# Softmax sums of one attention taken at the end of its slot, and sums and numerators of another from one pass over the exponentials

## The edit

In the front slot, `act_halves` is split: the copy of the sums (`act_sums`) moves to the end of the block's own slot on ScalarE, that of the numerators stays after the next slot's first exponential. `dve_sums` moves to the end of VectorE's slot, and `pe_turn_sums` to the end of TensorE's slot, between the two output products of the block before, into bank 3. The inversion comes first in VectorE's next slot, writes its inverses beside the sums in the same bank, and the message is made ahead of the first maximum instead of after it. The inverses are spread at step 3 instead of 5, into the other bank, the message product comes at step 5 instead of 7, and the first values product at 7 instead of 8. The normalisation of x for block b + 3 moves from step 6 to the end.

In the back slot, the products with the matrix of ones are gone. The values carry ones in their free columns, the two halves of a block go to two banks, and the sums take the way of the front: two copies on ScalarE and two sums on VectorE, four transposes, two small reciprocals and a copy, four transposes, and the message. The merge product comes after the next score of the last attention instead of before it. The table `ones2` and its load are gone.

```diff
...
@@ -243,6 +243,10 @@
     def q_bank(b):
 
         return 2 + b if not symbolic(b) and b < 2 else A
+
+    def sums_bank(b):
+
+        return 3 if has_after(b, 1) else PV[1]
 
     def tail_bank(b, part):
 
@@ -351,34 +355,39 @@
                 pe.wait_ge(neg_done, 2)
         if j >= 2:
             pe.wait_ge(exp_done, b * J + j - 1)
+        elif j == 1 and has_before(b, 1):
+            pe.wait_ge(rden_done, b)
         nc.tensor.matmul(ps[:, 2 + j % 2, :], KB[:, p, g, h * P:(h + 1) * P], Q[:, p, g, :], start=True, stop=True).then_inc(t_ready, 1)
 
     def pe_messages(pe, b, p, h):
         pe.wait_ge(exp_done, b * J + 4 * h + 4)
         if h == 0:
             pe.wait_ge(ve_ready, b + 1)
-            pe.wait_ge(msg_done, 2 * b)
+            pe.wait_ge(num_done, b)
             if not symbolic(b) and b == 0:
                 pe.wait_ge(ve_ones, 4)
                 pe.wait_ge(kl_done, 4)
         elif h == 2:
-            pe.wait_ge(halves_done, 2 * b)
+            pe.wait_ge(msg_done, 2 * b)
         for g in range(4):
             last = nc.tensor.matmul(ps[32 * g:32 * g + 32, PV[h // 2], :], VE[:, p, g, h, :], s.PT[:, (4 * h + g) % DEPTH, :], start=(h % 2 == 0), stop=(h % 2 == 1))
         last.then_inc(pv_done, 1)
 
     def pe_turn_sums(pe, b):
         pe.wait_ge(swapped_done, b + 1)
+        if has_after(b, 1):
+            pe.wait_ge(exp_done, (b + 1) * J)
+        else:
+            pe.wait_ge(halves_done, 2 * b + 2)
+        for c in range(4):
+            last = nc.tensor.transpose(ps[:, sums_bank(b), c * P:(c + 1) * P], s.dens[:, c * P:(c + 1) * P], s.ident)
+        last.then_inc(sums_turned, 1)
+
+    def pe_spread(pe, b):
+        pe.wait_ge(rden_done, b + 1)
         pe.wait_ge(halves_done, 2 * b + 2)
         for c in range(4):
-            last = nc.tensor.transpose(ps[:, PV[1], c * P:(c + 1) * P], s.dens[:, c * P:(c + 1) * P], s.ident)
-        last.then_inc(sums_turned, 1)
-
-    def pe_spread(pe, b):
-        pe.wait_ge(rden_done, b + 1)
-        pe.wait_ge(num_done, b + 1)
-        for c in range(4):
-            last = nc.tensor.transpose(ps[:, PV[0], c * P:(c + 1) * P], s.rrep[:, c * P:(c + 1) * P], s.ident)
+            last = nc.tensor.transpose(ps[:, PV[1], c * P:(c + 1) * P], s.rrep[:, c * P:(c + 1) * P], s.ident)
         last.then_inc(spread_done, 1)
 
     def pe_mlp_x(pe, b, h):
@@ -448,11 +457,13 @@
         act.wait_ge(max_turned, b + 1)
         nc.scalar.activation(Q[96:128, p, :, :], ps[96:128, A, :].unsqueeze(1).broadcast_to([32, 4, 512]), ACT.Copy).then_inc(max_rows, 1)
 
-    def act_halves(act, b):
+    def act_sums(act, b):
         act.wait_ge(pv_done, (b + 1) * HL)
         act.wait_ge(const_in, CONST)
         act.wait_ge(sums_turned, b)
         nc.scalar.activation(s.dens[:, :], ps[:, PV[1], :], ACT.Identity, scale=s.low_rows).then_inc(halves_done, 1)
+
+    def act_numerators(act, b):
         act.wait_ge(msg_done, 2 * b)
         nc.scalar.activation(s.num[:, :], ps[:, PV[1], :], ACT.Identity, scale=s.high_rows).then_inc(halves_done, 1)
 
@@ -509,22 +520,23 @@
             dve.wait_ge(hi_done, b + 1)
             nc.vector.tensor_tensor(s.m8[:, :, :, 1, 0:HL], s.mx[:, :, :, 0:HL], s.m8[:, :, :, 0, 0:HL], ALU.subtract).then_inc(max_split, 1)
 
-    def dve_normalise(dve, b):
+    def dve_sums(dve, b):
         dve.wait_ge(halves_done, 2 * b + 1)
         nc.vector.scalar_tensor_tensor(s.dens[:, :], ps[:, PV[0], :], s.high_rows, s.dens[:, :], ALU.mult, ALU.add).then_inc(swapped_done, 1)
-        dve.wait_ge(halves_done, 2 * b + 2)
-        nc.vector.scalar_tensor_tensor(s.num[:, :], ps[:, PV[0], :], s.low_rows, s.num[:, :], ALU.mult, ALU.add).then_inc(num_done, 1)
 
     def dve_invert(dve, b):
         dve.wait_ge(sums_turned, b + 1)
-        dve.wait_ge(num_done, b + 1)
-        sums = ps[:, PV[1], :].rearrange("p (n s t e) -> p n s t e", s=2, t=2, e=8)[:, :, :, :, 0]
-        inverses = ps[:, PV[0], 0:64].rearrange("p (n s t) -> p n s t", s=2, t=2)
+        sums, inverses = (ps[:, sums_bank(b), :].rearrange("p (n s t e) -> p n s t e", s=2, t=2, e=8)[:, :, :, :, e] for e in range(2))
         for half in range(2):
             nc.vector.reciprocal(inverses[:, :, half, :], sums[:, :, 1 - half, :]).then_inc(inverted, 1)
         dve.wait_ge(inverted, 2 * b + 2)
         dve.wait_ge(spread_done, b)
-        nc.vector.tensor_copy(s.rrep[:, :].rearrange("p (n d) -> p n d", d=8), ps[:, PV[0], 0:64].unsqueeze(2).broadcast_to([P, 64, 8])).then_inc(rden_done, 1)
+        nc.vector.tensor_copy(s.rrep[:, :].rearrange("p (n d) -> p n d", d=8),
+                              ps[:, sums_bank(b), :].rearrange("p (n e) -> p n e", e=8)[:, :, 1].unsqueeze(2).broadcast_to([P, 64, 8])).then_inc(rden_done, 1)
+
+    def dve_numerators(dve, b):
+        dve.wait_ge(halves_done, 2 * b + 2)
+        nc.vector.scalar_tensor_tensor(s.num[:, :], ps[:, PV[0], :], s.low_rows, s.num[:, :], ALU.mult, ALU.add).then_inc(num_done, 1)
 
     def dve_message(dve, b):
         dve.wait_ge(spread_done, b + 1)
@@ -532,7 +544,7 @@
         dve.wait_ge(h_ready, 2 * b)
         for half in range(2):
             part = slice(256 * half, 256 * half + 256)
-            nc.vector.tensor_tensor(s.msg[:, part], ps[:, PV[0], part], s.num[:, part], ALU.mult).then_inc(msg_done, 1)
+            nc.vector.tensor_tensor(s.msg[:, part], ps[:, PV[1], part], s.num[:, part], ALU.mult).then_inc(msg_done, 1)
 
     def dve_add(dve, b):
         dve.wait_ge(o_ready, b + 1)
@@ -712,12 +724,10 @@
                     elif j == 2 and tail:
                         pe_mlp_x(pe, b - 1, 0)
                     elif j == 3 and tail:
-                        pe_turn_sums(pe, b - 1)
+                        pe_spread(pe, b - 1)
                     elif j == 5 and tail:
-                        pe_spread(pe, b - 1)
-                    elif j == 7 and tail:
                         pe_mlp_message(pe, b - 1, 0)
-                    elif j == 8:
+                    elif j == 7:
                         pe_messages(pe, b, p, 0)
                     elif j == 9 and tail:
                         pe_mlp_x(pe, b - 1, 1)
@@ -733,8 +743,10 @@
                 if next_scores:
                     pe_max_turn(pe, b + 1)
                     if tail:
-                        for h in range(2):
-                            pe_mlp_out(pe, b - 1, h)
+                        pe_mlp_out(pe, b - 1, 0)
+                    pe_turn_sums(pe, b)
+                    if tail:
+                        pe_mlp_out(pe, b - 1, 1)
                 else:
                     ffn.pe_turn(pe, 5)
             for b in range(NB):
@@ -772,7 +784,7 @@
                 for j in range(J):
                     act_exp(act, b, j)
                     if j == 0 and has_before(b, 1):
-                        act_halves(act, b - 1)
+                        act_numerators(act, b - 1)
                     if not has_before(b, 1):
                         if j in (4, 5):
                             act_keys_rest(act, j - 4)
@@ -783,16 +795,17 @@
                             ffn.act_take(act, (j - 7) // 2)
                     if j == 3 and has_after(b, 2):
                         act_queries(act, b + 2, p)
-                    elif j == 8 and has_before(b, 1):
+                    elif j == 6 and has_before(b, 1):
                         act_relu(act, b - 1, 0)
                     elif j == 11 and has_before(b, 1):
                         act_relu(act, b - 1, 1)
                 side.act(act, b, p, (0, 1, 2))
+                act_sums(act, b)
                 if has_after(b, 1):
                     act_max_rows(act, b + 1, 1 - p)
             for b in range(NB):
                 slot(b, b % 2)
-            act_halves(act, NB - 1)
+            act_numerators(act, NB - 1)
             ffn.act_sign(act, 0, 0, 0)
             ffn.act_take(act, 5)
             ffn.act_high(act, 0, 0, 0)
@@ -830,10 +843,6 @@
                 fe.late_after_write(b, p)
                 for k in range(5):
                     ffn.dve_normalise(dve, k)
-                    if k == 1:
-                        dve_invert(dve, b - 1)
-                    if k == 1:
-                        dve_message(dve, b - 1)
                     if k:
                         ffn.dve_split(dve, k - 1)
                 side.all(dve)
@@ -847,24 +856,23 @@
                 ffn.dve_split(dve, 5)
 
             def slot(b, p):
+                if has_before(b, 1):
+                    dve_invert(dve, b - 1)
+                else:
+                    dve_moments(dve, 3, NB)
                 if has_before(b, 2):
                     dve_add(dve, b - 2)
-                if has_before(b, 1):
-                    dve_normalise(dve, b - 1)
-                else:
-                    dve_moments(dve, 3, NB)
                 fe.late_waits(dve, b, res_done)
                 fe.late_stats(b, p)
+                if has_before(b, 1):
+                    dve_numerators(dve, b - 1)
+                    dve_message(dve, b - 1)
```

(151 more changed lines are left out.)

## The computation

```python
def _layernorm(x, axis=-1, eps=1e-05):
    m = jnp.mean(x, axis=axis, keepdims=True)
    v = jnp.var(x, axis=axis, keepdims=True)
    return (x - m) / jnp.sqrt(v + eps)

def _L0_xattn_ref(x, source, ...):          # b = 8, D = 128, N = 512, H = 16, K = 128, DH = 8
    q = conv1(x, to_q_w, to_q_b)
    k = conv1(source, to_k_w, to_k_b)
    v = k
    k = jnp.einsum('bdm,mk->bdk', k, proj_k)
    v = jnp.einsum('bdm,mk->bdk', v, proj_k)
    qh = q.reshape(b, DH, H, N)
    kh = k.reshape(b, DH, H, K)
    vh = v.reshape(b, DH, H, K)
    scores = jnp.einsum('bdhn,bdhk->bhnk', qh, kh) / DH ** 0.5
    prob = jax.nn.softmax(scores, axis=-1)
    msg = jnp.einsum('bhnk,bdhk->bdhn', prob, vh).reshape(b, D, N)
    msg = conv1(msg, merge_w, merge_b)
    h = jnp.concatenate([x, msg], axis=1)
    h = conv1(h, mlp_w1, mlp_b1)
    ...                                     # batch norm with given moments
    h = jax.nn.relu(h)
    return conv1(h, mlp_w2, mlp_b2)

def _L2_xattn_ref(query, key, value, Wq, Wk, Wv, Wo):   # 32 heads of 16, 8 heads of keys and values
    ...
    k = jnp.repeat(k, rep, axis=1)
    v = jnp.repeat(v, rep, axis=1)
    scale = HEAD_DIM ** (-0.5)
    scores = jnp.einsum('bhqd,bhkd->bhqk', q, k) * scale
    probs = jax.nn.softmax(scores, axis=-1)
    out = jnp.einsum('bhqk,bhkd->bhqd', probs, v)
    out = out.transpose(0, 2, 1, 3).reshape(b, sq, DIM)
    return out @ Wo

x = x + _L0_xattn_ref(_layernorm(x), ctx_4096, ...)
x = x + _L0_ffn_ref(_layernorm(x), ...)
x = x + _L1_xattn_ref(_layernorm(x), ctx_4096, ...)
x = x + _L1_ffn_ref(_layernorm(x), ...)
x = x + _L2_xattn_ref(_layernorm(x), ctx_4096, ctx_4096, ...)
x = x + _L2_ffn_ref(_layernorm(x), ...)
x = x + _L3_xattn_ref(_layernorm(x), ctx_4096)
x = x + _L3_ffn_ref(_layernorm(x), ...)
```

## The kernel as it stood

| | |
|---|---|
| median of 3 runs | 881.51 us (880.76 to 886.53) |
| the profiled execution: its own time, its span | 880.68 us, 878.6 us |
| TensorE busy | 803.5 us (91%) |
| VectorE busy | 584.0 us (66%) |
| ScalarE busy | 347.4 us (40%) |
| GpSimd busy | 236.5 us (27%) |
| one front slot (from one `dens` sum on VectorE, 115.61 us, to the next, 139.38 us) | 23.8 us |
| one back slot (from one first reciprocal, 732.06 us, to the next, 760.69 us) | 28.6 us |
| TensorE busy from 110 to 135 us (front) | 22.32 of 25 us |
| TensorE busy from 752 to 779 us (back) | 26.42 of 27 us |

### Its profile

The page is one execution under the profiler, slowest core; times in us unless marked ns, Lnnn a source line. Parts: engine busy times, 40 slices in busy tenths (PEclk is TensorE's granted clock), DMA queues, the critical chain, the costliest instruction groups (busy, mean ns, idle before and its releaser), DMA issues. The chain is left out here.

```text
span 878.6 us, 11390 instructions
## 1 busy us (share of the span) xinstructions
PE 803.5 (91%) x3830; PEld 534.4 (61%) x3830; DVE 584.0 (66%) x1049; ACT 347.4 (40%) x594; POOL 236.5 (27%) x301
## 2 busy tenths in 40 slices
PE   7779989888799999998999999998888999999987
PEld 6534444444478888886887446865745666565545
DVE  4756676666658888887455804687557676777553
ACT  2556766777441222224331343321333333333410
POOL 3445445550222222211220012113112323231221
PEclk9989999999899999999999999999989999999999
DMA  7774445512032222214230940002431011110000
GB/s 223 249 226 167 174 172 179 179 37 96 0 104 96 96 95 95 95 49 170 94 96 24 362 172 1 1 1 66 109 92 37 19 31 49 50 27 22 13 13 24
DMA packets 34165, 83.55 MB, mean 95 GB/s; under 512 B 7298, under 2 KB 13188, under 8 KB 31012
## 3 DMA queue, kind: packets, MB, share of 16 engines
q1 hardware_dynamic: 31216, 79.28, 27.4%
q10 hardware_dynamic: 2900, 3.66, 1.4%
HBM read 65.47 MB, written 2.10 MB: 77 GB/s over the span
## 5 line engine op out<-in xcount | busy, mean ns | idle before, releaser
L504 DVE TENSOR_REDUCE mx<-ps 128x4 f32<-128x512 f32 x128 | 84.0, 686 | 29.7 <-PE ps L333 29.0
L925 POOL TENSOR_TENSOR RW<-RW,RB 128x1024 f32<-128x1024 f32 (+1 forms) x28 | 53.3, 1905 | 182.5 <-DMA RB<-in_base 170.4
L445 ACT ACTIVATE PT<-ps 128x512 f32<-128x512 f32 x128 | 73.1, 600 | 47.8 <-PE ps L354 46.2
L979 ACT ACTIVATE WH<-RB 128x1024 fp32r<-128x1024 f32 (+1 forms) x28 | 23.7, 847 | 146.5 <-DVE RB L993 107.3
L354 PE MATMUL ps<-Q,KB 128*128 128x512 f32 x128 | 66.0, 529 | 5.4 <-ACT Q L449 2.8
L333 PE MATMUL ps<-KB,Q 96*128 96x512 f32 x128 | 54.7, 443 | 15.7 <-DVE mx L504 11.8
L1024 PE MATMUL ps<-XH,WH 128*128 128x512 f32 x208 | 64.7, 392 | 0.0
L1024 PE MATMUL ps<-XH,WLO 128*128 128x512 f32 x208 | 64.1, 389 | 0.0
L1024 PE MATMUL ps<-XLO,WH 128*128 128x512 f32 x208 | 64.1, 389 | 0.0
L2101 POOL TENSOR_TENSOR be_var<-be_mv,eps 128x1 f32<-128x1 f32 x40 | 7.8, 195 | 205.4 <-DVE be_mv L1986 205.3
L999 DVE TENSOR_TENSOR WLO<-RB,WH 128x1024 fp32r<-128x1024 f32 (+1 forms) x28 | 31.4, 1122 | 45.8 <-ACT WH L979 45.8
(11 more groups left out here) (341 smaller groups left out, 1813.6 us busy)
## 6 DMA issues: line engine op xcount, KB each, us to landing
SW<-in_w SPq DMA_DIRECT2D x7, 1536.0 KB, 6.6
SB<-in_base SPq DMA_DIRECT2D x7, 1536.0 KB, 10.7
Q<-QH SPq DMA_DIRECT2D x120, 64.0 KB, 2.0
RW<-in_w SPq DMA_DIRECT2D x14, 512.0 KB, 3.6
RB<-in_base SPq DMA_DIRECT2D x14, 512.0 KB, 4.5
Q<-QL SPq DMA_DIRECT2D x60, 64.0 KB, 2.0
RW<-in_w SPq DMA_DIRECT2D x14, 256.0 KB, 2.9
RB<-in_base SPq DMA_DIRECT2D x14, 256.0 KB, 3.2
```

The costliest lines, as they stand in the source:

```text
L445: nc.scalar.activation(s.PT[:, j % DEPTH, :], ps[:, 2 + j % 2, :], ACT.Exp, scale=SCALE).then_inc(exp_done, 1)
L504: nc.vector.tensor_reduce(s.mx[:, q, g, 0:HL], ps[:, j % 2, :].rearrange("p (h k) -> p h k", h=HL), AX.X, ALU.max).then_inc(s_taken, 1)
L925: self.nc.gpsimd.tensor_tensor(part(s.RW, first, p), part(s.RW, first, p), part(s.RB, first, p), ALU.subtract).then_inc(self.diff_done, 1)
L979: self.nc.scalar.activation(part(s.WH, first, p), part(s.RB, first, p), ACT.Copy).then_inc(self.whi_done, 1)
```

## Timing with the edit

New time over old: 0.9951, so close to no change.

With the change the kernel takes 877.75 us (median of 20 runs, 873.89 to 885.44) beside 882.4 us of the kernel before (20 runs, 876.57 to 889.88): a ratio of 0.9951, with a 95% interval of 0.993 to 0.9972. It is faster by 0.5%, a little over 4 us. One execution further down, of the kernel with the turn inside the next slot (896.0 us), fell in a slower state of the chip and is left out of that kernel's time. The profiled execution of after took 884.2 us by its own time, with a span of 882.2 us, well above its kernel's median, so spans of the two profiles aren't compared here, only stretches inside them.

The account below looks back on a forecast made before the run. The prediction took TensorE to bound both stretches. From 881.5 us it subtracted 2 us for the back and 3.5 us for the front, giving 876 us, range 868 to 882 us, with a 0.70 chance of a change within 1%.

Parts of the forecast that it names:

- TensorE bounds both stretches: Front and back: TensorE is busy 22.32 of 25 us and 26.42 of 27 us, so other engines count only when it waits.
- The front gains 0.5 us a slot: First attention: shorter TensorE waits for spread inverses and maxima, no work removed; 0.5 us a slot, 3 to 4 us in all.
- the spread inverses: Front: TensorE waits 2.6 us for them in six slots; with the inversion early, this wait goes.
- half of 0.9 us for the maxima: Front: TensorE waits 5.6 us for maxima in six slots; with the message ahead of them, about half goes.
- the turn of the sums: Front, end of the slot: the turn may wait 0.2 us.
- The back gains 0.7 us of TensorE's work in a slot: Grouped attention: ones products (1.76 us) go, eight transposes (about 1.0 us) come; near 6 us over eight slots, 1 to 3 kept.
- the forecast wait at the spreading of the inverses: Back, full slots: most of the longer chain hides behind the dense products, leaving a wait of about 0.4 us.
- For the end: Back, slots without dense products, at the start and the end: 1 to 2 us of waiting each.
- The other side: Strongest counter-case: ScalarE's copies and transposes waiting for five handovers cost 1.5 us per back slot, ending at 884 us.

## Review

### Why the prediction was right in its total, and wrong in its terms

The prediction was 876 us, 868 to 882, and a change within 1%; 877.75 us was measured, 0.5% faster. Three terms make the outcome: the gain in the front, the first attention; a loss there in one slot; and the back, the grouped attention. None came out as forecast. The main cause of the gain is the front's order: a steady slot of the first attention fell from 23.8 to 22.0 us. Most of it was lost again in one slot of 30.0 us, where one VectorE instruction waited out one of GpSimd. The rest of the change, in the grouped attention, is worth nothing that could be measured. That the time fell in the range is luck: without the loss, which wasn't foreseen, the kernel took 867.8 us, just below the range.

- *TensorE bounds both stretches, and only its own order and its waits count.* The runs agree. VectorE's long reciprocals went from the back, 27.8 us of its busy time in the kernel before (16 of 1738 ns), and with the back's part alone the kernel took 882.81 us beside 882.94.

- *The front gains 0.5 us a slot, 3 to 4 us in all.* This is the term that was mis-sized: a steady slot gained 1.8 us. The forecast counted the named waits of TensorE, 0.4 us a slot for the spread inverses and half of 0.9 us for the maxima, and charged the turn of the sums, four transposes moved to the slot's end, 0.2 us more. The named waits fell by 0.8 us, about as it had them. But the turn went into time in which TensorE couldn't go on in any case. ScalarE's copy of the rows of maxima (1.87 us) sets the start of the next slot, and from its start to the slot's first product it is 1.92 us with the turn and 1.92 us without it. So the slot lost the turn's time, 0.4 to 0.5 us, besides the waits; for the remaining 0.5 us the trace names no cause. Two of the moves had to come together. Undone one at a time, in a kernel without the loss of the next item, they gave this: with the message multiplied behind the first maximum again, a slot took 22.84 us instead of 21.96, and TensorE's message product waited 0.6 us for it. With the turn put inside the next slot it took 24.25 us, more than the 23.78 us of the kernel before, since the inversion and the residual's addition behind it came late and TensorE waited 1.8 us for the addition.

- *Nothing in the front was forecast to get longer.* This step was missing, and it cost more than the whole gain that is left. The normalisation of x, 0.54 us of VectorE work from SBUF to SBUF, moved from the middle of VectorE's slot to its end. In one slot it came 0.38 us behind GpSimd's subtraction of 128 x 3072 elements and took 6.58 us. The inversion is next in VectorE's order, so TensorE waited 5.7 us, and the 10 us behind that ran at a mean granted clock of 0.71, at the lower of its levels of 1.2 and 2.4 GHz for the first 5 of them. With GpSimd made to wait for the normalisation, 0.68 us in that slot, and VectorE's order untouched, the slot took 21.93 us at full clock and the kernel 867.8 us beside 882.94, ratio 0.9825 (0.9784 to 0.9866). With the normalisation put back to the middle of VectorE's slot it took 869.97 us, 0.9881 (0.9835 to 0.9927). So the change as it stands leaves 8 us in that slot (30.03 beside 21.93 us); by the ratios of the two mended kernels beside its own 0.9951 it is 6 to 11 us.

 The Trainium skill, "SBUF — State Buffer", section "Who interferes with whom", states that `tensor_scalar` in a two-port mode and a GpSimd instruction take the same pair of ports, and that whoever issues first holds it for the whole instruction while "the other **fully blocks**". The traces agree with the order deciding: 6.58 us behind the subtraction, 0.54 us ahead of it. The profile shows the exclusion and not the ports; that these are its cause is the page's statement.

- *The back gains 0.7 us of TensorE's work in a slot and keeps 1 to 3 us in all.* The mechanism was right, the size at the end was not. In a steady slot 0.35 us was left (28.66 to 28.31 us), with the forecast wait at the spreading of the inverses (0.5 us beside 0.4). For the end, where no scores hide the new handovers, 1 to 2 us were forecast; from the last copy of the rows of maxima to the attended product it took 2.8 us longer (40.66 beside 37.85 us). There TensorE was busy for 1.12 of 3 us instead of 1.75, and the 6 us behind ran at a granted clock of 0.72 instead of 1.00, a cost that the forecast didn't have. The forecast's own terms also add up to less than it took: near 6 us, less 0.4 us in each of four or five full slots, less 1 to 2 us at the start and at the end, is about 0 to 2 us and not 1 to 3. The back's part alone measured 882.81 us, a ratio of 0.9994 (0.9967 to 1.0021), which is 2.9 us faster to 1.9 us slower. Whether it gains or costs 1 us stays open, and the interval doesn't rule the forecast out.

- *The other side: ScalarE's copies ahead of the next exponential and the handovers in TensorE's order cost 1.5 us in every back slot.* That didn't happen: a steady slot of the back got 0.35 us shorter. The two copies run from 758.55 to 759.8 us while TensorE has the products of the dense part until 762 us.

The front alone took 877.0 us, ratio 0.9942 (0.9914 to 0.997), which can't be told from the whole change's 0.9951. The total was near the forecast by luck: a gain a slot that was forecast at less than a third of its size stood beside a loss that wasn't in the sum at all.

### What to carry to other kernels

Look for the wait that a slot's boundary has in any order (here a 1.87 us copy on ScalarE) and put the next hand-over chain's TensorE work under it: here the turn of the sums went there and the next slot started no later. When a short SBUF to SBUF instruction of VectorE moves, lay its new start over GpSimd's long instructions in the trace, and if it can come second, let GpSimd wait for it; a wait of 0.7 us there took 8 us off the slot. Work that leaves the bounding engine in the middle of a pipeline can come back at its tail, where nothing covers the longer chain: 1.05 us gained in three slots stood beside 2.8 us there.

### What the runs showed of the hardware

A VectorE `tensor_scalar` with float32 input and output in SBUF, started while GpSimd had a `tensor_tensor` running, lasted until 0.3 us after that one's end in four cases: 87.19 to 93.77 us beside an end at 93.49 in the whole change, 90.33 to 96.90 beside 96.62 with the front alone, 48.75 to 50.60 beside 50.31 with the back alone, and 47.66 to 49.49 beside 49.21 with the normalisation back in the middle of the slot. In the kernel before one started 0.10 us ahead of such an end (49.52 beside 49.62 us) and took its usual 0.54 us. VectorE work of other forms wasn't held where it was looked at. In the whole change the statistics of a block (one input, in SBUF) and the sum of the numerators took their usual time while GpSimd's subtraction ran from 139.59 to 146.32 us:

```profile
139.59 6.73 POOL L109 TENSOR_TENSOR SW<-SW,SB 128x3072 f32<-128x3072 f32 x1
...
142.29 0.69 DVE L158 BATCH_NORM_STATS2 mstats<-X 128x6 f32<-128x512 f32 x1
...
142.90 0.73 DVE L539 SCALAR_TENSOR_TENSOR num<-ps,halves,num 128x512 f32<-128x512 f32 x1
```

The same section of the Trainium skill's "SBUF — State Buffer" says that an instruction with at most one SBUF input outside those modes doesn't contend; by this trace, it holds. In three of the other slots of the whole change the normalisation started 0.4 us ahead of the subtraction (139.18 beside 139.59 us; in the fourth 3.9 us ahead) and took 0.54 us, so 0.8 us of difference in the start decided between 0.54 and 6.58 us.
